# Softmax attention: a new order of VectorE's lower halves, of the query rotation and of the weight splits

### What does this kernel compute?

```python
q = rms_norm((x @ wq).reshape(B, L, 16, 128), q_norm_w)
k = rms_norm((x @ wk).reshape(B, L, 4, 128), k_norm_w)
v = (x @ wv).reshape(B, L, 4, 128)
k_ctx = rms_norm((ctx @ wk_ctx).reshape(B, T, 4, 128), k_norm_w)
v_ctx = (ctx @ wv_ctx).reshape(B, T, 4, 128)
q = q * cos + rotate_half(q) * sin
k = k * cos + rotate_half(k) * sin
k_full, v_full = concat([k_ctx, k]), concat([v_ctx, v])
probs = softmax(q @ k_full.T / sqrt(128) + causal_mask)
out = (probs @ v_full).reshape(B, L, 16 * 128) @ wo
```

### Which lines change?

VectorE: the row sums of the key squares and the lower value half become two steps. In a turn, the lower halves of the transposed probabilities of units 0 and 1 now stand ahead of the context's lower value half and of both key-row steps of turn n + 1. (The change's own words count the units from 1.) GpSimd: the second query rotation stands ahead of its half of the lower half of x. ScalarE and VectorE: the weight splits stand elsewhere. The output weights' upper half goes to the head of the "start" turn, behind a wait for the last projection of the turn before. In the "pre" turn, the two key-value weights are split apart, and the query weights' halves come last.

```diff
--- before.py
+++ after.py
@@ -1468,11 +1468,13 @@
 
                 def weights_hi(which, k):
 
-                    act.wait_ge(loaded[which], 16 * k * (2 if which == "wkv" else 1))
+                    if which != "wkv_ctx":
+                        act.wait_ge(loaded[which], 16 * k * (2 if which == "wkv" else 1))
                     if which == "wq":
                         act.copy(flat(wq[0]), flat(raw_wq)).then_inc(hi["w"], 1)
                     elif which == "wkv":
                         act.copy(flat(wkv[0]), raw_wkv[:, 0, :, :].rearrange("p a b -> p (a b)")).then_inc(hi["w"], 1)
+                    elif which == "wkv_ctx":
                         act.copy(flat(wkv_ctx[0]), raw_wkv[:, 1, :, :].rearrange("p a b -> p (a b)")).then_inc(hi["w"], 1)
                     else:
                         act.copy(flat(wo[0]), flat(raw_wo)).then_inc(hi["w"], 1)
@@ -1552,7 +1554,7 @@
                 b_tiles()
                 b_tile(10, 10)
                 b_tile(11, 11)
-                b_tile(12, 12, between=lambda: weights_hi("wkv", 1))
+                b_tile(12, 12, between=lambda: (weights_hi("wkv", 1), weights_hi("wkv_ctx", 1)))
                 b_tile(13, 13, between=lambda: xn_hi(0))
                 b_tile(14, 14, between=lambda: ctx_hi(0))
                 b_tile(15, 15)
@@ -1574,6 +1576,9 @@
 
                 def turn(g, b, n, pos, odd):
                     first, front, prep = pos == "first", pos != "last", pos not in ("pen", "last")
+                    if pos == "start":
+                        act.wait_ge(full["wo"], 2 * n)
+                        weights_hi("wo", g + 1)
                     exps(0, n, first)
                     exps(1, n, first)
                     exps(2, n, first)
@@ -1586,8 +1591,6 @@
                         kv_part("kv_ctx", 1, n + 1, 1 - odd)
                     probsT_hi(0, n)
                     probsT_hi(1, n)
-                    if pos == "start":
-                        weights_hi("wo", g + 1)
                     if prep:
                         ctx_hi(n + 2)
                     if front:
@@ -1597,8 +1600,6 @@
                     if front:
                         square_q(n + 1, 0)
                         copy_q(n + 1, 1)
-                    if pos == "pre":
-                        weights_hi("wkv", g + 2)
                     if prep:
                         xn_hi(n + 2)
                     if front:
@@ -1609,6 +1610,8 @@
                     oT_hi(0, n)
                     if pos == "last":
                         quantise_first()
+                    if pos == "pre":
+                        weights_hi("wkv", g + 2)
                     oT_hi(1, n)
                     if pos == "last":
                         evict_first()
@@ -1617,9 +1620,11 @@
                         keysT_hi(n + 1)
                         qT_hi(0, n + 1)
                     if pos == "pre":
+                        weights_hi("wkv_ctx", g + 2)
+                    if front:
+                        qT_hi(1, n + 1)
+                    if pos == "pre":
                         weights_hi("wq", g + 2)
-                    if front:
-                        qT_hi(1, n + 1)
                 turns(act, turn)
                 tiles()
 
@@ -1717,10 +1722,10 @@
                         q_rotate(n + 1, 0)
                         pool.wait_ge(done["s"], 4 * n + 4)
                         q_norm(n + 1, 0)
+                        q_rotate(n + 1, 1)
                     if prep:
                         xn_lo(n + 2)
                     if front:
-                        q_rotate(n + 1, 1)
                         q_norm(n + 1, 1)
                 turns(pool, turn)
                 constants()
@@ -1752,12 +1757,14 @@
                     dve.wait_ge(hi_sem, k)
                     dve.tensor_tensor(dst_pair[1], ps_ap, f32(dst_pair[0]), ALU.subtract).then_inc(out_sem, 1)
 
-                def kv_squares(i, name, m, odd):
+                def k_squares(i, m):
+                    dve.wait_ge(lk["sqk"], 2 * m + i + 1)
+                    dve.tensor_reduce(k_ss[:, i, :], sq_k[:, :, :], AX.X, ALU.add).then_inc(lk["ssk"], 1)
+
+                def v_lo(i, m, odd):
                     v = v_of[odd]
                     kvp = kv_ps[i].rearrange("p (t c) -> p t c", t=TB)
-                    o = TB if name == "kv" else 0
-                    dve.wait_ge(lk["sqk"], 2 * m + i + 1)
-                    dve.tensor_reduce(k_ss[:, i, :], sq_k[:, :, :], AX.X, ALU.add).then_inc(lk["ssk"], 1)
+                    o = 0 if i else TB
                     dve.wait_ge(hi["v"], 2 * m + i + 1)
                     dve.tensor_tensor(v[1][:, o:o + TB, :], kvp[:, :, HD1:2 * HD1], f32(v[0][:, o:o + TB, :]), ALU.subtract)
 
@@ -1848,10 +1855,12 @@
                 b_yn(16, 16)
                 dve.wait_ge(w_lo, 2)
                 weight_lo("wq", 3)
-                kv_squares(0, "kv", 0, 0)
+                k_squares(0, 0)
+                v_lo(0, 0, 0)
                 dve.wait_ge(rope_w, 1)
                 self_rotate(0)
-                kv_squares(1, "kv_ctx", 0, 0)
+                k_squares(1, 0)
+                v_lo(1, 0, 0)
                 self_rows(0)
                 ctx_rows(0)
                 b_y(16, 16)
@@ -1877,7 +1886,8 @@
                     if pos == "last":
                         first_moments()
                     if front:
-                        kv_squares(0, "kv", n + 1, 1 - odd)
+                        k_squares(0, n + 1)
+                        v_lo(0, n + 1, 1 - odd)
                     invert(2, n)
                     normalise(2, n)
                     if front:
@@ -1885,24 +1895,24 @@
                     invert(3, n)
                     normalise(3, n)
                     if front:
-                        kv_squares(1, "kv_ctx", n + 1, 1 - odd)
+                        k_squares(1, n + 1)
+                    probsT_lo(0, n)
+                    probsT_lo(1, n)
+                    if front:
+                        v_lo(1, n + 1, 1 - odd)
                         self_rows(n + 1)
-                    probsT_lo(0, n)
-                    if front:
                         ctx_rows(n + 1)
-                    probsT_lo(1, n)
                     probsT_lo(2, n)
                     probsT_lo(3, n)
                     if pos == "last":
                         first_scale()
                     if pos == "start":
                         weight_lo("wo", 4 * g + 4)
-                    if pos == "pre":
-                        weight_lo("wkv", 4 * g + 5)
-                        weight_lo("wkv_ctx", 4 * g + 6)
                     if prep:
                         xn_lo(n + 2)
                     oT_lo(0, n)
+                    if pos == "pre":
+                        weight_lo("wkv", 4 * g + 5)
                     oT_lo(1, n)
                     if pos == "last":
                         second_moments()
@@ -1910,13 +1920,15 @@
                         keysT_lo(n + 1)
                         qT_lo(0, n + 1)
                     if pos == "pre":
-                        weight_lo("wq", 4 * g + 7)
+                        weight_lo("wkv_ctx", 4 * g + 6)
                     residual(0, n, first)
                     if pos == "last":
                         second_scale()
                     if front:
                         qT_lo(1, n + 1)
                     residual(1, n, first)
+                    if pos == "pre":
+                        weight_lo("wq", 4 * g + 7)
                 turns(dve, turn)
                 tiles()
```

More of the change, by code:

```diff
@@ L1619, in turn @@
                     if pos == "pre":
-                        weights_hi("wq", g + 2)
+                        weights_hi("wkv_ctx", g + 2)
                     if front:
                         qT_hi(1, n + 1)
+                    if pos == "pre":
+                        weights_hi("wq", g + 2)
                 turns(act, turn)
```

### What did one profiled run look like?

One profiled execution on the slowest core, in us unless ns is written; L12 is line 12 of the kernel. 1 busy time (PEld: TensorE's weight loads), 2 busy tenths in 40 slices (PEclk: granted clock), 3 DMA queues, 4 the chain that ended last, 5 costly groups with the idle time before them and its releaser, 6 DMA issues.

```text
span 1808.1 us, 29841 instructions
## 1 busy us (share of the span) xinstructions
PE 1685.3 (93%) x9988; PEld 1354.7 (75%) x9988; DVE 1248.8 (69%) x2803; ACT 1046.9 (58%) x2094; POOL 843.9 (47%) x872
## 2 busy tenths in 40 slices
PE   7999999599888999999999998999999999888987
PEld 7999989355456888888888887888888888744443
DVE  4333665299776676776767777676876767689995
ACT  5645554166566565665656656566674665556664
POOL 1111111055466455464554645536455463268786
PEclk9999999799998999999999999999999999999999
DMA  8744566423433212223122132221214221322121
GB/s 301 287 200 173 237 241 267 177 76 103 144 135 129 85 56 70 70 67 137 54 72 68 60 112 87 71 70 62 78 47 140 71 70 46 111 94 70 52 70 41
DMA packets 94073, 203.55 MB, mean 113 GB/s; under 512 B 8336, under 2 KB 42128, under 8 KB 89616
## 3 DMA queue, kind: packets, MB, share of 16 engines
q1 hardware_dynamic: 93968, 202.22, 31.6%
HBM read 157.23 MB, written 44.96 MB: 112 GB/s over the span
## 4 chain that ended last, share of the span: by engine, by line
PE 27%; DVE 22%; issue 11%; POOL 8%; ACT 2%; DVEq 0%; POOLq 0%
PE c_A L65 7%; PE c_C L65 5%; PE c_D L65 4%; PE c_B L65 4%; DVE c_probs L1793 3%; POOL d_h L979 3%; DVE c_probs L1811 3%; DVE c_probsT_lo L1753 3%; ACT c_probs L1532 2%; PE c_C L1366 2%; DVE c_k_ss L1760 1%; PE d_ps L830 1%; DVE d_up L1048 1%; DVE c_v_lo L1762 1%; POOL c_q_a L1656 1%
## 5 line engine op out<-in xcount | busy, mean ns | idle before, releaser
L1532 ACT ACTIVATE c_probs<-c_probs,c_n_bias,c_q_scale 128x384 f32<-128x384 f32 (+1 forms) x256 | 192.5, 753 | 187.3 <-DVE c_n_bias L1800 185.6
L1674 POOL TENSOR_TENSOR c_k_sse<-c_k_ss,c_consts 128x2 f32<-128x2 f32 x64 | 12.5, 196 | 451.5 <-DVE c_k_ss L1760 451.4
L1811 DVE TENSOR_SCALAR c_probs<-c_probs,c_p_inv 128x384 f32<-128x384 f32 (+1 forms) x256 | 104.7, 452 | 4.6
L65 PE MATMUL c_D<-c_wq_hi,c_xnT_hi 128*128 128x512 f32 x256 | 105.8, 413 | 0.0
L65 PE MATMUL c_D<-c_wq_hi,c_xnT_lo 128*128 128x512 f32 x256 | 100.7, 393 | 0.0
L65 PE MATMUL c_D<-c_wq_lo,c_xnT_hi 128*128 128x512 f32 x256 | 100.0, 390 | 0.0
L1753 DVE TENSOR_TENSOR c_oT_lo<-c_A,c_oT_hi 128x512 fp32r<-128x512 f32 x64 | 43.9, 690 | 73.5 <-ACT c_oT_hi L1546 73.5
L1753 DVE TENSOR_TENSOR c_probsT_lo<-c_B,c_probsT_hi 128x768 fp32r<-128x768 f32 x64 | 69.6, 1088 | 30.1 <-ACT c_probsT_hi L1541 30.1
L65 PE MATMUL c_A<-c_probsT_hi,c_v_hi 128*128 128x512 f32 x224 | 89.1, 398 | 0.0
L65 PE MATMUL c_A<-c_probsT_lo,c_v_hi 128*128 128x512 f32 x224 | 88.9, 397 | 0.0
L65 PE MATMUL c_A<-c_probsT_hi,c_v_lo 128*128 128x512 f32 x224 | 88.9, 397 | 0.0
(11 more groups left out here) (300 smaller groups left out, 5876.9 us busy)
## 6 DMA issues: line engine op xcount, KB each, us to landing
a_ffn_raw<-in_ffn_w SPq DMA_DIRECT2D x8, 3072.0 KB, 17.2
a_ffn_raw<-in_ffn_w SPq DMA_DIRECT2D x8, 2496.0 KB, 10.8
c_raw_xn<-xnT SPq DMA_DIRECT2D x64, 256.0 KB, 3.4
c_raw_ctx<-in_ctxT SPq DMA_DIRECT2D x32, 512.0 KB, 4.9
c_x_res<-xw SPq DMA_DIRECT2D x32, 512.0 KB, 3.7
xw<-c_y SPq DMA_DIRECT2D x32, 512.0 KB, 2.8
ffn_ternary<-a_ffn_out SPq DMA_DIRECT2D x4, 1536.0 KB, 14.9
ffn_ternary<-a_ffn_out SPq DMA_DIRECT2D x4, 1248.0 KB, 8.9
```

Source lines behind the costliest of these rows:

```text
L65: mm = pe.matmul(out, a, b, start=(k == 0), stop=(k == n - 1))
L1532: ins = act.activation(probs[:, u, j, 0:kb * P], probs[:, u, j, 0:kb * P], ACT.Exp, bias=n_bias[:, u, j:j + 1], scale=q_scale[:, u // 2, h ...
L1811: ins = dve.tensor_scalar(row, row, p_inv[:, u, j:j + 1], None, ALU.mult)
```

### What were the times without the change?

| | |
|---|---|
| time, median of 3 runs | 1814.08 us (1812.07 to 1814.75) |
| profiled execution: time | 1809.83 us |
| profiled execution: span | 1808.1 us |
| TensorE matmul busy | 1685.3 us (93%) |
| TensorE weight load busy | 1354.7 us (75%) |
| VectorE busy | 1248.8 us (69%) |
| ScalarE busy | 1046.9 us (58%) |
| GpSimd busy | 843.9 us (47%) |
| mean granted TensorE clock | 0.979 |

### Did it help?

Change in run time: -1.5%.

| | before | after |
|---|---|---|
| time, median of 4 runs each | 1813.07 us | 1784.36 us (1783.5 to 1787.59) |
| ratio | 1 | 0.9848, 95% interval 0.9831 to 0.9864 |
| span of the profiled execution | 1808.1 us | 1783.0 us |
| VectorE busy | 1248.8 us | 1306.1 us |
| mean granted TensorE clock | 0.979 | 0.981 |

The change made the kernel 28.7 us faster. That is past the low end of the predicted range, by 3.6 us. The span of the profiled execution fell by 25.1 us, since the profiled execution before was one of the faster ones (1809.83 us). One of four executions of the repeat of the whole change, told under the experiments, took 2836.0 us at a granted clock of 0.555 in place of 0.98, and every ratio here leaves it out.

The account below looks back on a forecast made before the run. The prediction took TensorE to bound the attention turns, so only its waits could yield gains. Savings of 8 + 10 + 3 + 3.5 less 3.5 made 21 us, taken as 20: forecast 1794 us, range 1788 to 1805 us.

Parts of the forecast that it names:

- VectorE's halves remove a wait in every turn: Fourth unit's transposes wait for the second unit's lower half, 31 times, 0.26 us each; moving that half earlier gives -8 us.
- the wait vanishes and TensorE then has no other: In every turn the second unit's lower half comes some 1.2 us earlier, ending TensorE's wait at the fourth unit's transposes.
- the moved rows fall into VectorE's own wait for the third unit: Key-row steps moved on VectorE fill its existing wait for the third unit; their readers come later on TensorE.
- the rotation and the output weights' copy free the turns that begin a group: Query transposes' wait for GpSimd's rotation, 7 times, 11.6 us: -9 to -11 us, plus -3 us of clock regained.
- the late query weights' lower half costs 3.5 us and the other new places save as much: Before a group's last turn: TensorE waits about 1.2 us in three turns, +3.5 us; key-value weights' new places save about that.
- VectorE might pace the turns: Strongest way to a slower time: waits reappear at other transposes, late query-weight halves cost 11 us, 1825 us; slower: chance 0.03.
- The terms other than the first: Query-row waits at group starts -10 us, clock regained -3 us, late query weights +3.5 us, key-value weights' places about -3.5 us.

### Why was the prediction right in kind and too small?

The main cause of the gain is VectorE's new order. TensorE's transposes of the fourth unit waited in every turn for the lower half of the second unit's probabilities. With VectorE's move alone 12.8 us went out of the 23 ordinary turns (of 31; the others begin or end a group of heads or are the first of a round of the loop), and the kernel took 1799.3 us instead of 1812.9 us. With the other parts already in place the same move was worth 18.3 us.

- **That VectorE's halves remove a wait in every turn: right. Its size, 8 us: wrong, and the step that failed.** The term was taken from the list of waits, 31 times 0.26 us. The list counts idle time from the shown end of the last matmul to the next start. Here that shown end lies past the time at which the next could have started: eight transposes are shown 1.04 us long and are followed after 0.88 us when nothing holds them. From start to start the place took 1.25 or 1.38 us before and 0.87 us after, and with two smaller pieces beside it a turn lost 0.45 or 0.66 us, twice what the list says. Over 23 ordinary turns that is 13.1 us; with the other turns, 18 us stand where the sum had 8.
- **That the wait vanishes and TensorE then has no other: right.** Ordinary turns fell to 30.89 us each, and the chain of waits runs through TensorE alone. It took less than was moved: with only the context's key rows behind the second unit's half, 0.52 us of work, the kernel already took 1800.2 us.
- **That the moved rows fall into VectorE's own wait for the third unit: right in effect.** A pair of them took 2.76 us in its new place and not 0.47 us, but VectorE had the room: its listed waits ahead of the third unit's half fell from 30.1 to 3.1 us over the kernel, and TensorE waits for none of it in an ordinary turn.
- **That the rotation and the output weights' copy free the turns that begin a group, -10 us, and give back clock, -3 us: right in direction, somewhat too large, and with one cause left out.** With both parts and without VectorE's the three lengths that begin there fell by 11.2 us, and by 10.8 us in the whole change. Before, the granted clock was 0.95 in two of them (of TensorE's two levels, 1.2 and 2.4 GHz, it stood at the upper one but for a short stretch); after, it was 1.00 in all three. The prediction laid the delay to ScalarE's copy of the output weights. GpSimd did lose 1.60 us behind that copy, but it lost 2.1 us more where one of its steps ran beside VectorE's subtraction of the same weights and took 2.81 us, not 0.75 us. The change leaves that collision in place, and two waits for the query rows, 0.55 and 0.93 us, remain.
- **That the late query weights' lower half costs 3.5 us and the other new places save as much: right.** Three waits of 0.70 to 0.75 us make the lengths that end a group 1.1 us longer than an ordinary turn each, 3.4 us; before, these lengths stood 1.2 to 1.3 us above an ordinary one, without this wait. They fell by 2.05 us, near the 1.7 us that three ordinary turns gained. With the weights' new places alone they grew by 1.9 us: VectorE's move made the room for them, as the same waits are 1.43 to 1.47 us with all of the change but that move.
- **That VectorE might pace the turns, for 1825 us: not so.** The waits did not come back at other transposes of ordinary turns, and moving less than half of the steps gave nearly the whole gain there, 11.0 of 12.8 us.
- **The range.** The terms other than the first came to 13 us in the prediction and to about 9 us measured (1814.6 to 1805.5 us, the kernel without VectorE's move), the first to 8 and to 18 us. The two errors are of opposite sign, and the first is the larger by far.

The lengths of the first turn and of the 17th (the second round of the loop over groups) together grew by 2.3 us in the run with the rotation and the splits, and fell by 1.1 us in the whole change. Of the 2.3 us 1.6 us are pace in the first: its last stretch took 10.21 us at a granted clock of 0.83, and 8.59 us at 1.00 before. What stays open is why the clock fell there in that execution.

### What carries over to other kernels?

Read a wait of TensorE from start to start, beside a place where the same instructions run unhindered, not from the idle time in the list: here a wait listed at 0.26 us cost 0.45 to 0.66 us a turn. In a loop whose turns all have the same small wait, find the step that ends it and look at what stands just ahead of it on its engine; moving half a microsecond of other work behind it was enough here. And look at the longer, rarer stalls with it: time saved ahead of a stall that another engine sets only lengthens the stall. With VectorE's move alone the three waits for the query rows grew by 0.3 to 0.8 us each; the same move was worth 13.6 us alone and 18.3 us once those waits had been taken out.

### What did the runs show of the hardware?

VectorE and GpSimd hold each other up, on whole instructions. The scaling of the key rows, a 128x128 float32 multiply by a per-partition scalar from SBUF to SBUF, took 274 to 287 ns before, where it stood clear of GpSimd's large steps. In its new place it had a median of 1340 ns (278 to 1582). GpSimd's timeline in an ordinary turn after the change, while VectorE's two scalings started at 891.07 us and took 2.76 us together:

```profile
890.11 2.37 POOL L1649 TENSOR_TENSOR c_ctxT_lo<-c_raw_ctx,c_ctxT_hi 128x1024 fp32r<-128x1024 f32 x1
892.45 1.29 POOL L1661 TENSOR_TENSOR c_q_a<-c_q_raw,c_q_cos 128x512 f32<-128x512 f32 x1
```

VectorE's two instructions started at 891.07 us and were done at 893.83 us, one GpSimd instruction's end after the other (892.48 and 893.74 us). VectorE's subtractions that read PSUM kept their length beside GpSimd's: 0.95 us at 889.87 us, as before. It goes the other way as well. In a group's first turn after, GpSimd and then VectorE:

```profile
834.01 2.30 POOL L1673 TENSOR_TENSOR c_q_sse<-c_q_ss,c_consts 128x4 f32<-128x4 f32 x1
```

```profile
833.98 2.28 DVE L1744 TENSOR_TENSOR c_wo_lo<-c_raw_wo,c_wo_hi 128x2048 fp32r<-128x2048 f32 x1
```

An addition of four columns, 0.20 us elsewhere, took 2.30 us, until 836.31 us, beside a VectorE subtraction of two SBUF operands that ran until 836.26 us. That delays the rotation behind it by 2.1 us, more than the 0.55 us that TensorE then waits for the query rows of this turn. The same VectorE subtraction met another GpSimd step before the change, where it ran from 836.38 to 839.21 us:

```profile
837.00 2.81 POOL L1658 TENSOR_TENSOR c_q_b<-c_q_raw,c_q_sin 128x256 f32<-128x256 f32 x1
```

The like step just ahead of it took 0.75 us. The Trainium skill has the rule (SBUF — State Buffer, section "Who interferes with whom"): VectorE and GpSimd share a pair of ports; a VectorE instruction in a two-port mode, which a scaling between SBUF tensors can enter, or one with two SBUF inputs, contends with a GpSimd instruction that reads SBUF, and in the two-port case whoever issues first holds the pair for its whole instruction. These numbers agree with it in both directions, though the trace does not name the mode of the scaling.

TensorE's clock did not follow the length of a stall alone. Behind the listed waits of 2.2 to 3.1 us in a group's first turn (nine of them: before, with VectorE's move alone, and with the context's key rows alone) the granted clock over the 34 to 37 us that follow the turn's key transposes was 0.91 or 0.95 in seven and 1.00 in two, whose waits were 2.72 and 3.05 us. Where these waits were 1.5 us or less (the rotation alone, and the whole change) it was 1.00 in all.
